# The reciprocal of the history lengths, moved from behind unit 3's sums on VectorE to the start of unit 1's second quad, in a recommender kernel

## The edit

The one instruction `dve.reciprocal` leaves its place behind the sums of unit 3 (in the program's order: behind the masked sums of quads 5 and 6) and is put into unit 1, behind the masked sums of quad 1 and in front of those of quad 2. Its operands and its semaphore are the same.

```diff
                 if unit - 1 in SCORED_IN:
                     difference(SCORED_IN[unit - 1])
+                if unit == 1:
+                    dve.reciprocal(inv_len[:, :], pair_len).then_inc(inv_len_ready, 1)
                 masked_sum(2 * unit)
                 if unit >= DELAY:
                     attended_sum(unit - DELAY, (0, 1, 2) if unit in SCORED_IN else range(UNIT_PAIRS))
                 if unit in SCORED_IN:
                     maximum(SCORED_IN[unit])
-                if unit == 3:
-                    dve.reciprocal(inv_len[:, :], pair_len).then_inc(inv_len_ready, 1)
                 if unit == PART_UNITS + 2:
```

## What the kernel has to compute

```python
cand = candidate_features @ Wi + bi
hist = history_features @ Wi + bi                 # 512 x 200 x 64
hidden = relu((cand @ Wq)[:, None, :] + hist @ Wk)
scores = where(seq < history_length, hidden @ Wv, -1e9)
attn = softmax(scores, axis=1)
interest = einsum('bs,bse->be', attn, hist)
avg = sum(hist * mask, axis=1) / history_length
x = concatenate([interest, cand, avg], axis=1)
# three layers of matmul, batch norm and relu, one output column, sigmoid
```

## Where the time went without the edit

| | before |
|---|---|
| median of 3 runs (lowest to highest) | 203.04 us (201.72 to 203.57) |
| profiled execution, its own time | 204.24 us |
| span of the profiled execution | 202.2 us |
| TensorE matmul busy | 191.1 us (94%) |
| VectorE busy | 169.0 us (84%) |
| ScalarE busy | 132.9 us (66%) |
| GpSimd busy | 78.6 us (39%) |
| history loads, share of 16 DMA engines | 74.6% |

### One profiled run, no edit

The page is one execution under the profiler, slowest core; times in us unless marked ns, Lnnn a source line. Parts: engine busy times, 40 slices in busy tenths (PEclk is TensorE's granted clock), DMA queues, the critical chain, the costliest instruction groups (busy, mean ns, idle before and its releaser), DMA issues.

```text
span 202.2 us, 7534 instructions
## 1 busy us (share of the span) xinstructions
PE 191.1 (94%) x2628; PEld 101.6 (50%) x2628; DVE 169.0 (84%) x996; ACT 132.9 (66%) x434; POOL 78.6 (39%) x116
## 2 busy tenths in 40 slices
PE   7798899999999999999999999999999999798783
PEld 3244556554556546464645464555646464444431
DVE  0438668999999899898999999998989889989990
ACT  2027456676858686877777777857697767567353
POOL 7910024184708071534435260707162533304400
PEclk9999999999999999999999999999999999999995
DMA  6999999898989988999989897988979893000000
GB/s 182 389 425 415 416 368 346 291 322 294 327 308 302 340 254 275 298 305 321 344 292 353 253 350 267 308 313 292 351 240 351 261 321 153 5 3 0 3 2 0
DMA packets 10230, 53.79 MB, mean 266 GB/s; under 512 B 1105, under 2 KB 2001, under 8 KB 10194
## 3 DMA queue, kind: packets, MB, share of 16 engines
q1 hardware_dynamic: 9906, 52.95, 74.6%
q10 hardware_dynamic: 288, 0.37, 0.7%
HBM read 53.32 MB, written 0.00 MB: 264 GB/s over the span
## 4 chain that ended last, share of the span: by engine, by line
PE 85%; DMA 5%; ACT 4%; DVE 3%; issue 2%; SPq 1%; DVEq 0%; ACTq 0%
PE hist_ps L479 44%; PE ring_ps L514 21%; PE ring_ps L526 12%; PE attn_ps L546 6%; DMA history<-history_dram 5%; DVE kept L656 1%; ACT hidden L366 1%; DVE inv_len L730 1%; PE hist_ps L579 1%; ACT L435 1%; PE ring_ps L584 1%; ACT x L396 1%; ACT x L404 1%; DVE scratch L671 1%; ACT x L400 1%
## 5 line engine op out<-in xcount | busy, mean ns | idle before, releaser
L479 PE MATMUL hist_ps<-history,params 64*64 64x400 f32 x1008 | 116.0, 504 | 2.6 <-DVE kept L656 2.3
L656 DVE SCALAR_TENSOR_TENSOR kept<-item,lens,hist_ps 128x200 f32<-128x200 f32 x256 | 97.5, 418 | 21.2 <-PE hist_ps L479 16.9
L366 ACT ACTIVATE hidden<-ring_ps,query 128x200 f32<-128x200 f32 x256 | 88.5, 433 | 38.8 <-PE ring_ps L514 38.7
L514 PE MATMUL ring_ps<-kept,params 64*64 64x400 f32 x512 | 59.2, 496 | 0.5 <-ACT hidden L366 0.5
L671 DVE CUSTOM_DVE_ANT_0 scratch<-attn_ps,kept 128x200 f32<-128x200 f32 x188 | 59.5, 361 | 0.0
L479 PEld LDWEIGHTS hist_ps<-history,params 64*64 64x64 f32 x1008 | 42.0, 132 | 32.1 <-issue 22.6
L302 POOL TENSOR_SCALAR part_a<-weights,inv_sum,params 128x200 bf16<-128x200 f32 x17 | 8.5, 502 | 97.1 <-DVE inv_sum L686 97.1
L514 PEld LDWEIGHTS ring_ps<-kept,params 64*64 64x64 f32 x512 | 24.7, 133 | 18.8 <-issue 14.9
L319 POOL TENSOR_TENSOR product_sb<-spread_copy,kept 128x400 f32<-128x400 f32 x26 | 26.6, 1040 | 2.7 <-ACT spread_copy L372 1.7
L546 PEld LDWEIGHTS attn_ps<-parts,spread 64*64 64x64 bf16 x480 | 14.2, 105 | 25.2 <-DVE attended L671 15.4
L526 PE MATMUL ring_ps<-hidden,wv_rows 128*32 128x200 f32 x512 | 25.3, 336 | 0.7 <-ACT hidden L366 0.7
(11 more groups left out here) (69 smaller groups left out, 76.2 us busy)
## 6 DMA issues: line engine op xcount, KB each, us to landing
history<-history_dram SPq DMA_DIRECT2D x63, 800.0 KB, 5.7
history<-history_dram SPq DMA_DIRECT2D x2, 400.0 KB, 5.6
candT<-candidates_dram SPq DMA_DIRECT2D x1, 256.0 KB, 7.0
params<-parameters_dram SPq DMA_DIRECT2D x1, 248.5 KB, 13.8
params<-parameters_dram ACTq DMA_DIRECT2D x1, 226.5 KB, 2.7
lens_raw<-lengths_dram ACTq DMA_DIRECT2D x1, 136.5 KB, 3.9
probability<-result SPq DMA_DIRECT2D x1, 2.0 KB
```

The source lines that it names most:

```text
L366: act.activation(hidden[:, g % HID_SLOTS, v, :], ring_bank("keys", 2 * unit + v)[:, at * SEQ:(at + 1) * SEQ], ACT.Relu, bias=query[:, 2 * ...
L479: product = pe.matmul(hist_ps[64 * h:64 * h + 64, g % HIST_BANKS, 0:QCOLS], param("wi", rows), history[rows, unit % LOAD_SLOTS, h, 2 * at: ...
L514: product = pe.matmul(ring_bank("keys", 2 * unit + v)[64 * j:64 * j + 64, 0:QCOLS], key_weights(h), kept[64 * h:64 * h + 64, first:first + ...
L656: dve.scalar_tensor_tensor(out=kept[:, g % KEPT_SLOTS, u, :], in0=item[:, :], scalar=pair_len[:, col:col + 1], in1=hist_ps[:, g % HIST_BAN ...
```

## Measured

Change in run time: -1.2%.

| | before | after |
|---|---|---|
| median | 203.06 us | 200.98 us |
| ratio of the times, 95% interval | | 0.9883 [0.9839, 0.9927] |
| profiled execution, its own time | 204.24 us | 201.51 us |
| span of the profiled execution | 202.2 us | 199.5 us |
| TensorE matmul busy | 191.1 us | 190.4 us |

The changed kernel is faster. By the interval it saves 1.5 to 3.3 us (203.06 us times 1 - 0.9927 and 1 - 0.9839); by the medians of all executions it is 2.1 us.

The account below looks back on a forecast made before the run. VectorE was taken to bound the kernel for a moment at the reciprocal's old place, TensorE's order deciding once it is gone. The sum was 203.04 - 1.3 = 201.7 us, 8 times in 10 between 200.8 and 203.0 us.

Parts of the forecast that it names:

- the new place is free: Behind the sums of quad 1: VectorE idles 2.77 us there, so the reciprocal costs nothing and leaves 1.0 us to spare.
- the wait goes whole: Before quad 10's projection: TensorE's 1.21 us idle time vanishes, since quad 7's sums end 1.67 us earlier; saves 1.2 to 1.5 us.
- the history loads may take back a part: From 23 us, DMA fully busy: an earlier TensorE could meet an 819 KB unit, estimated at 2.0 us, not yet landed.
- The rival by which the loads give the whole gain back: TensorE runs into the loads, and earlier sums meet attention work in worse order: 203.04 + 1.2 = 204.2 us; no separate chance.
- the time lost is not won back later: After quad 10's projection at 20.74 us: TensorE is busy all but 0.03 us of the stretches shown, so lost time stays lost.
- no term is added: In the sum: only the removed wait before quad 10's projection counts, 1.2 to 1.5 us, taken as 1.3 us.

## Afterwards

### Why the prediction was right in its mechanism and missed the size of the first measurement

The main cause: in its old place the reciprocal (1.75 us) delayed the masked sums of quad 7, which free a PSUM bank for the projection of quad 10, and TensorE stood still 1.21 us for them. In the new place VectorE waits 2.77 us for quad 2 anyway. A second reciprocal in the old place cost another 3.4 us (in its trace 1.61 us of idle time and 1.59 us of a lowered TensorE clock), a second one in the new place 0.2 us, and leaving the reciprocal out altogether saved no more than moving it (201.91 us without it, 201.55 us with it moved, 202.93 us before).

- That the new place is free, since the reciprocal ends some 1.0 us before quad 2 is ready: right. The trace after shows 0.92 us left, and even two reciprocals there, which hold back the sums of quad 2, took 201.77 us.
- That the wait goes whole, for 1.2 to 1.5 us, and that 1.3 us is the likeliest: right in size. From the first key matmuls to the first scores, the stretch that holds the wait, TensorE takes 11.49 us before and 9.98 us after the change, and 10.36 us in a second trace of the changed kernel: a saving of 1.51 and 1.13 us. Run again, twelve times, the changed kernel saved 1.4 us (0.8 to 2.1).
- That the history loads may take back a part: right, and it can be placed. TensorE now reaches unit 6 before its load is there; its weight loads waited for it 0.54 us in the first trace of the changed kernel and 0.92 us in the second, where the chain of waits runs over that load and the stretch is 0.38 us longer. The rival by which the loads give the whole gain back, to 204.2 us, is not borne out.
- That the time lost is not won back later: not contradicted, though a few tenths of a us could hide in the scatter. Behind the first scores the trace of the kernel before takes 177.0 us and the one with two reciprocals in the old place 176.2 us; four traces of kernels with nothing in the old place take 176.4 to 177.8 us.
- The step that failed is "no term is added": the sum counted the wait alone and put all that lies ahead of its stretch at nothing, without a reason, and on that sum a gain of over 1% got a chance of only 0.13. The first measurement was a gain of 1.2%, 2.1 us by the medians (1.5 to 3.3 us by the interval), where 1.3 us was forecast. In the two profiled executions the missing term is the landing of the first history loads. That of the kernel before waited 1.20 us for the load of its second quad, and its key matmuls began at 13.70 us; those of the changed kernel began at 12.21 us. So the 2.7 us between the two spans is 1.49 us of landing and 1.51 us of the removed wait, less 0.30 us behind the scores. The change does not make that landing: with two reciprocals in the old place the key matmuls began at 12.75 us.
- What is over 1.4 us in the first measurement looks like luck. It rests on three executions of the changed kernel, of which two (200.41 and 200.45 us) lie under the lowest of the twelve when the same kernel ran again (200.65 to 203.12 us). How much of the luck was landing isn't shown, since one execution of each kernel is profiled. The two intervals (1.5 to 3.3 and 0.8 to 2.1 us) share 1.5 to 2.1 us, so the change is worth about what was forecast or a little more; whether it is over 1% these runs don't settle.

Not tried: what sets the landing of the first loads, and an earlier load of unit 6.

### What to carry to other kernels

An instruction that nobody needs soon is best put where its engine waits for another one anyway, and the timeline of that engine gives the room to the tenth of a microsecond (here a wait of 2.77 us for 1.75 us of work, of which 0.92 us was left). In the old place its price was the idle time of the engine behind it, not its own length, until that idle time grew long enough to lower the clock as well. Where a gain is of the size of the scatter of a start-up wait (1.3 us forecast here, 1.49 us between the two traces), compare a stretch that begins behind that wait in both traces, widen the chances by it, and don't trust a handful of executions.

### What the runs showed of the hardware that was not expected

- An idle time of 1.21 us left TensorE's granted clock at 1.00; one of 2.82 us, made by a second reciprocal in the old place, was followed, 0.8 us after work began again, by 3.6 us at 0.51 to 0.56, which cost about as much again as the added idle time (1.59 us beside 1.61 us).
- A reciprocal of 128x256 float32 takes 1.75 us on VectorE, 6.8 ns an element of a partition, where a masked sum of 128x200 takes 0.42 us, 2.1 ns. The Trainium skill, page "VectorE: DVE Perf Modes", section "First, the fixed hardware budget", says that the reciprocal is an iterated division; no run here shows how it works inside, only that it is 3.3 times as slow.
- The weight loads that wait for the load of unit 6 start at 20.01, 20.54, 20.73 and 20.76 us in four traces (the changed kernel twice, with a second reciprocal in the new place, and without any), whose loads up to there are the same.
